# Windowed attention with its scores and attended values contracted over 64 rows instead of 128

**Trace summary.** How to read it: one execution, slowest core, us unless ns; L and a number is a source line. 1 busy time by engine, 2 the same in 40 slices (tenths; PEclk the granted TensorE clock), 3 DMA queues, 4 the chain that set the end, 5 groups by cost and what they waited for, 6 DMA issues and landing times.

```text
span 2174.6 us, 59059 instructions
## 1 busy us (share of the span) xinstructions
PE 1912.4 (88%) x23984; PEld 1231.2 (57%) x24176; DVE 1636.6 (75%) x2426; ACT 1318.4 (61%) x2295; POOL 1180.0 (54%) x1044
## 2 busy tenths in 40 slices
PE   5327799999999999999998999999999999878997
PEld 2103566666666666666665666656666666525775
DVE  4686777778778777878777877777777877547997
ACT  3133666776676666666676666766667666545443
POOL 3001666576555765557755677555675655302764
PEclk8658999999999999999999999999999999989999
DMA  3000454334544444434444443444434443210000
GB/s 119 0 0 10 106 140 100 96 94 106 132 99 98 99 114 133 99 92 103 104 118 106 104 103 97 107 129 99 99 91 108 104 100 94 65 50 1 1 1 20
DMA packets 110937, 187.11 MB, mean 86 GB/s; under 512 B 25679, under 2 KB 43725, under 8 KB 109773
## 3 DMA queue, kind: packets, MB, share of 16 engines
q1 hardware_dynamic: 110668, 183.32, 33.6%
HBM read 21.76 MB, written 1.05 MB: 10 GB/s over the span
## 4 chain that ended last, share of the span: by engine, by line
PE 56%; ACT 18%; DVE 13%; issue 6%; DMA 4%; SPq 2%; POOL 1%; another core or an unknown queue 0%; DVEq 0%; ACTq 0%; POOLq 0%
PE bank L523 9%; PE bank L534 8%; PE bank L467 6%; PE bank L494 6%; PE bank L442 4%; ACT arena L851 4%; DMA arena<-xres 3%; DVE arena L1219 3%; PE bank L444 3%; PE bank L443 3%; ACT arena L845 2%; PE bank L702 2%; PE bank L692 2%; ACT arena L826 2%; ACT arena L827 2%
## 5 line engine op out<-in xcount | busy, mean ns | idle before, releaser
L1219 DVE SCALAR_TENSOR_TENSOR arena<-bank,arena 128x512 f32<-128x512 f32 x768 | 516.0, 735 | 1.4 <-ACT arena L827 1.0
L1436 POOL TENSOR_TENSOR arena<-arena 128x512 f32<-128x512 f32 x192 | 244.0, 1271 | 454.1 <-ACT arena L827 454.1
L1446 POOL TENSOR_TENSOR arena<-arena 128x512 f32<-128x512 f32 x192 | 246.8, 1286 | 284.9 <-DVE arena L1219 284.9
L857 ACT ACTIVATE arena<-bank 128x512 f32<-128x512 f32 x192 | 114.7, 597 | 352.1 <-PE bank L523 352.1
L1233 DVE TENSOR_REDUCE arena<-bank 128x8 f32<-128x512 f32 x192 | 132.3, 689 | 244.2 <-remote 244.2
L523 PEld LDWEIGHTS bank<-arena 128*64 128x64 f32 x6144 | 198.3, 140 | 200.9 <-ACT arena L851 121.1
L523 PE MATMUL bank<-arena 128*64 128x64 f32 x6144 | 225.0, 227 | 52.5 <-ACT arena L851 52.5
L494 PEld LDWEIGHTS bank<-arena 128*32 128x32 f32 x12288 | 180.3, 110 | 147.4 <-issue 146.5
L1447 POOL TENSOR_TENSOR arena<-arena 128x512 f32<-128x512 f32 x192 | 257.4, 1340 | 0.0
L1227 DVE SCALAR_TENSOR_TENSOR arena<-bank,arena 128x1024 f32<-128x1024 f32 x192 | 233.8, 1218 | 16.8 <-POOL arena L1447 12.5
L1451 POOL TENSOR_TENSOR arena<-arena 128x512 f32<-128x512 f32 x192 | 200.5, 1044 | 63.8 <-DVE arena L1243 63.8
(11 more groups left out here) (242 smaller groups left out, 3674.0 us busy)
## 6 DMA issues: line engine op xcount, KB each, us to landing
arena<-arena SPq DMA_DIRECT2D x384, 128.0 KB, 2.3
arena<-arena SPq DMA_DIRECT2D x768, 64.0 KB, 2.0
arena<-arena SPq DMA_DIRECT2D x96, 384.0 KB, 3.4
arena<-in_wqkv SPq DMA_DIRECT2D x6, 1536.0 KB, 8.4
arena<-arena SPq DMA_DIRECT2D x96, 96.0 KB, 3.6
arena<-in_wo SPq DMA_DIRECT2D x6, 512.0 KB, 5.4
xraw<-xres SPq DMA_DIRECT2D x24, 128.0 KB, 3.2
arena<-xres SPq DMA_DIRECT2D x24, 128.0 KB, 3.2
```

Of the source, the lines that this page charges most:

```text
L1219: ins = dve.scalar_tensor_tensor(t4[:, o, :], bank[a][:, :], lp[:, pi // GROUPS // B, gain:gain + 1], rot_s[:, at_ + t, :], ALU.mult, ALU. ...
L1436: pool.tensor_tensor(sqs[:, i % 2, :], sqb[:, i % 2, 0, :], sqb[:, i % 2, 1, :], ALU.add).then_inc(p["sqadd"], 1)
L1446: pool.tensor_tensor(dst[:, 0, :], t4[:, 0, :], t4[:, 1, :], ALU.subtract)
```

**Starting point.**

- median of 3 runs: 2168.96 us (2164.8 to 2170.26)
- profiled execution, own time: 2176.45 us
- its span in the trace: 2174.6 us
- TensorE matmul busy: 1912.4 us, 88%
- VectorE busy: 1636.6 us, 75%
- ScalarE busy: 1318.4 us, 61%
- GpSimd busy: 1180.0 us, 54%
- mean share of the 16 transfer engines, 500 to 1500 us: 0.41 to 0.44
- granted TensorE clock, 500 to 1500 us: 0.98 to 1.00 of full speed

**Reference program.**

```python
def attn_layer(x, Wqkv, qs, ksc, Wo):
    qkv = x @ Wqkv
    q, k, v = jnp.split(qkv, 3, -1)
    ...
    q = l2norm(q) * qs
    k = l2norm(k) * ksc
    q = q * cos * scale + rotate_half(q) * sin * scale
    k = k * cos * inv + rotate_half(k) * sin * inv
    out = local_attention(q, k, v)
    return out @ Wo

def local_attention(q, k, v):
    ...
    sim = jnp.einsum('bhwie,bhwje->bhwij', bq, bk2) * QK_SCALE
    sim = jnp.where(mask, -jnp.finfo(sim.dtype).max, sim)
    attn = jax.nn.softmax(sim, -1)
    out = jnp.einsum('bhwij,bhwje->bhwie', attn, bv2)

for i in range(DEPTH):
    x = attn_layer(shift_tokens(x), Wqkv[i], q_scale[i], k_scale[i], Wo[i]) + x
    x = ffn_layer(shift_tokens(x), ln_g[i], ln_b[i], W1[i], b1[i], W2[i], b2[i]) + x
```

**Modification.** Scores: q is no longer spread over zeros. A head takes 64 rows (partitions 0 to 63 or 64 to 127), and the two heads of a pair of heads write to banks 5 and 6. The scores of both units of a pair are now done together in the first of its turns; a unit is now one head of each of the two pairs of heads over all 16 windows. Attended values: the 128 keys of a transposed block are contracted in two halves of 64 rows, into banks 4 and 2. Those banks are shared with the values, the norms and the transposes. The reciprocal norm goes to SBUF (`rn`) and is read from there. The staging of q and k is doubled, k goes out in eight transfers as q does, and scaling and placing are done one turn of the loop later. The feed-forward works in bank 7 alone, with its steps spread over other turns; its code is left out here, as is the loading of the output weights in another order of rows.

```diff
-FIRST, LAST = -4, NU + 2 * UNITS - 3
+FIRST, LAST = -4, NU + UNITS + 4
...
-        qbd = take(2 * 2 * 2 * T).rearrange("p (s p2 h t) -> p s p2 h t", s=2, p2=2, h=2)
+        qb = take(2 * 2 * T).rearrange("p (s p2 t) -> p s p2 t", s=2, p2=2)
         kb = take(2 * 2 * (WIN + T)).rearrange("p (s p2 t) -> p s p2 t", s=2, p2=2)
         vflat = take(2 * 2 * 4 * GD)
 
         vb = vflat.rearrange("p (s o m d) -> p s o m d", s=2, o=2, m=4)
-        qst = take(2 * T).rearrange("p (a t) -> p a t", a=2)
-        kst = take(2 * T).rearrange("p (a t) -> p a t", a=2)
+        qst = take(2 * 2 * T).rearrange("p (s a t) -> p s a t", s=2, a=2)
+        kst = take(2 * 2 * T).rearrange("p (s a t) -> p s a t", s=2, a=2)
+        rn = take(2 * T).rearrange("p (s t) -> p s t", s=2)
...
-        pts = take(4 * 2 * 128).rearrange("p (j k c) -> p j k c", j=4, k=2)
+        pts = take(4 * 128).rearrange("p (j c) -> p j c", j=4)
...
                 need(sp, p["scale_dve"], i + 1)
                 for pair in range(2):
-                    for a in range(2):
-                        if i % 2 == K:
-                            sp.dma_start(kb[64 * a:64 * a + 64, pi % 2, pair, WIN:], kst[64 * pair:64 * pair + 64, a, :]) \
-                                .then_inc(k_in, 16)
-                            continue
-                        for h in range(2):
-                            to, of = 64 * a + HALF * h, 64 * pair + HALF * h
-                            sp.dma_start(qbd[to:to + HALF, pi % 2, pair, h, :], qst[of:of + HALF, a, :]).then_inc(q_in, 16)
+                    for h in range(2):
+                        of = 64 * pair + HALF * h
+                        for a in range(2):
+                            to = 64 * h + HALF * a
+                            if i % 2 == K:
+                                sp.dma_start(kb[to:to + HALF, pi % 2, pair, WIN:], kst[of:of + HALF, pi % 2, a, :]) \
+                                    .then_inc(k_in, 16)
+                            else:
+                                sp.dma_start(qb[to:to + HALF, pi % 2, pair, :], qst[of:of + HALF, pi % 2, a, :]) \
+                                    .then_inc(q_in, 16)
...
+                n, u, i = un // UNITS, un % UNITS, un + 4
                 if u == 0 and 0 <= n + 1 < ROWS and n + 1:
                     shift_tokens(n + 1)
-                if 0 <= i - 1 < 2 * NG:
-                    place(i - 1)
-                if un % 2 and 0 <= pi + 1 < NG:
-                    shift_values(pi + 1)
-                if u == 1 and 0 <= n - 1 < ROWS:
+                if u == 2 and 0 <= n - 1 < ROWS:
                     shift_row(n - 1)
+                if 0 <= i - 2 < 2 * NG:
+                    place(i - 2)
+                if un % 2 == 0 and 0 <= un // 2 < NG:
+                    shift_values(un // 2)
...
             def norms(i):
+
                 need(pe, p["sqadd"], i + 1)
-                need(pe, p["scale_dve"], i)
+                need(pe, p["o_out"], min(i - 4, NU))
+                need(pe, p["log_act"], i)
                 pe.matmul(bank[2][:, :], blocks_s[:, :], sqs[:, i % 2, :], start=True, stop=True).then_inc(p["n2_mm"], 1)
...
-            def scores(un):
-                pi, hf = un // 2, un % 2
-                need(pe, p["sub_dve"], un)
-                if hf == 0:
-                    need(pe, k_in, 64 * (pi + 1))
-                    need(pe, q_in, 128 * (pi + 1))
-                first = un % UNITS % 2 == 0
+            def scores(pi):
+
+
+                need(pe, p["sub_dve"], 2 * pi)
+                need(pe, k_in, 128 * (pi + 1))
+                need(pe, q_in, 128 * (pi + 1))
                 for wl in range(UW):
-                    t0 = (hf * UW + wl) * WIN
                     at_ = 64 * slot(wl)
-                    for hd in range(GH):
-                        pe.matmul(bank[5][WIN * hd:WIN * hd + WIN, at_:at_ + 64],
-                                  qbd[:, pi % 2, hd // 2, hd % 2, t0:t0 + WIN],
-                                  kb[:, pi % 2, hd // 2, t0:t0 + 2 * WIN],
-                                  start=(wl == 0), stop=False)
-                pe.matmul(bank[5][:, :], identb[:, :], maskb[:, 0:512] if first else maskb[:, 512:1024],
-                          start=False, stop=True).then_inc(p["s_mm"], 1)
...
             def turn(un):
 
                 need(pe, p["norm_pool"], un + 1)
+                need(pe, p["log_act"], min(un + 5, 2 * NG))
                 need(pe, p["o_out"], un)
                 for j in range(4):
-                    mm = pe.transpose(bank[6][:, 128 * j:128 * j + 128],
+                    mm = pe.transpose(bank[2][:, 128 * j:128 * j + 128],
                                       probs[:, un % 2, 2 * j:2 * j + 2, :].rearrange("p w k -> p (w k)"), ident_s[:, :])
                 mm.then_inc(p["t_mm"], 1)
 
             def attend(un):
-                pi, hf = un // 2, un % 2
+
+
+                pi, h = un // 2, un % 2
                 need(pe, p["pt_out"], un + 1)
-                need(pe, p["v_out"], 2 * pi + 2)
+                need(pe, p["v_out"], min(un + 3, 2 * NG))
+                need(pe, p["o_out"], un)
                 need(pe, v_shifted[pi % 2], 32 * (pi // 2 + 1))
-
-
-                for pair in range(2):
-                    for j in range(4):
-                        for h in range(2):
-                            o = bank[6][64 * h:64 * h + 64, 256 * pair:256 * pair + 256] \
-                                .rearrange("p (m k o q) -> p m k o q", m=2, k=2, o=2)
-                            hd = 2 * pair + h
-                            mm = pe.matmul(o[:, j // 2, :, j % 2, :],
-                                           vb[:, pi % 2, 1 - j % 2, 2 * hf + j // 2, DH * hd:DH * hd + DH],
-                                           pts[:, j, :, WIN * hd:WIN * hd + WIN], start=True, stop=True)
+                for j in range(4):
+                    for x in range(2):
+                        at_ = 128 * x + 64 * (j // 2) + WIN * (j % 2)
+                        for k in range(2):
+                            rows = slice(64 * k, 64 * k + 64)
+                            for pair in range(2):
+                                hd, to = 2 * pair + h, WIN * (2 * pair + x)
+                                mm = pe.matmul(bank[(4, 2)[k]][64 * pair:64 * pair + 64, at_:at_ + WIN],
+                                               vb[rows, pi % 2, 1 - j % 2, 2 * x + j // 2, DH * hd:DH * hd + DH],
+                                               pts[rows, j, to:to + WIN], start=True, stop=True)
                 mm.then_inc(p["pv_mm"], 1)
...
             need(pe, z["cm_done"], B)
             for un in range(FIRST, LAST):
-                n, u, i, pi = un // UNITS, un % UNITS, un + 4, un // 2
-                if 0 <= un < NU:
-                    scores(un)
+                n, u, i = un // UNITS, un % UNITS, un + 4
+                if un % 2 == 0 and 0 <= un < NU:
+                    scores(un // 2)
                 if 0 <= i < 2 * NG:
                     project(i)
-                if 0 <= pi + 1 < NG:
-                    values(pi + 1, un % 2, min(max(n - (u < 6), 0), ROWS))
+                if 0 <= i - 1 < 2 * NG:
+                    norms(i - 1)
+                if 0 <= un + 1 < 2 * NG:
+                    values(un + 1)
+                between_values_and_turn(n, u)
                 if 0 <= un - 1 < NU:
                     turn(un - 1)
-                row_work(n, u)
+                between_turn_and_attend(n, u)
                 if 0 <= un - 1 < NU:
                     attend(un - 1)
-                if 0 <= i < 2 * NG:
-                    norms(i)
-                if u == 5 and 0 <= n - 1 < ROWS:
-                    gate(n - 1, 2)
+                behind_attend(n, u)
...
             def rnorm(i):
-
                 need(act, p["n2_mm"], i + 1)
+                need(act, p["rn_act"], i)
                 act.activation(lnb, bank[2][:, :], ACT.Ln, bias=floor, scale=LN_SCALE).then_inc(p["log_act"], 1)
                 need(act, p["log_act"], i + 1)
-                act.activation(bank[2][:, :], lnb, ACT.Exp, bias=consts[:, 3:4], scale=-0.5).then_inc(p["rn_act"], 1)
+                need(act, p["scale_dve"], i - 1)
+                act.activation(rn[:, i % 2, :], lnb, ACT.Exp, bias=consts[:, 3:4], scale=-0.5).then_inc(p["rn_act"], 1)
...
             def turned_out(un):
                 need(act, p["t_mm"], un + 1)
+                need(act, p["pv_mm"], un)
+                act.activation(pts, bank[2][:, :].rearrange("p (j c) -> p j c", j=4), ACT.Copy).then_inc(p["pt_out"], 1)
+
+            def heads_out(un):
+
+                kk = un % UNITS
+                need(act, p["pv_mm"], un + 1)
+                if kk == 0:
+                    need(act, p["y_mm"], un // UNITS)
                 for k in range(2):
-                    rows = slice(64 * k, 64 * k + 64)
-                    ins = act.activation(pts[rows, :, k, :], bank[6][rows, :].rearrange("p (j c) -> p j c", j=4), ACT.Copy)
```

(168 more changed lines are left out.)

80 lines of the change are left out of this document (38 added, 42 removed).

**Estimate beforehand.** Attention, about 1,680 of 2,169 us, was taken as bound by TensorE and waits between engines. A new loop of 19.1 us plus 1.2 contention, 20.3 against 17.5 per pair, gave +265 us less compression: 2,410 us, range 2,270 to 2,520.

**After the run.** Change in run time: +16.0%.

The changed kernel took 2518.16 us (median of 4 runs, 2504.14 to 2523.86) against 2169.61 us of the kernel before in the same comparison. The ratio is 1.160, 95% interval 1.155 to 1.166: 349 us slower.

What follows compares the result with a forecast made beforehand.

Steps and rivals of the forecast that it cites:

- The rival: Attention section, follow-up runs: 64-row tiles or shared banks cost the time; 2,400 us or more with the earlier order; chance not given.
- some compression: Attention section: an unsized amount taken off 96 pairs times 2.8 us, +265 us, to reach 2,410 us.
- The slack argument: From scaled q to scores: over 4 us of slack less a unit of 8.75 us is negative.
- The terms of the loop: Steps of the new loop per pair, from scores through VectorE work to q transfers: 19.1 us, 20.3 with contention.
- scores until the first maximum: Start of the loop: scores of both units of a pair, 1.5 us.
- two scalings: VectorE in the loop: two scalings, 2.4 us per pair, plus 1.2 us for contention with GpSimd.
- wait of the first rotation for the squares: In the loop: a wait for squares, 0.4 us per pair.
- row work: VectorE in the loop: row work, 1.1 us per pair.
- Contention on the scaling: Scaling with its factor from SBUF, beside GpSimd: may take 2.4 us; one in two gives +1.2 us per pair.
- TensorE's saving: Attention section: about 1 us less per unit; scores from 1.10 to near 0.6 us, attended values drop as well.

**Why the prediction was right.**

**The main cause.** The changed kernel is 349 us slower above all because scaling and placing q one turn later closes a loop: scores, masks and projection on TensorE, squares on ScalarE, rotation, second maximum and scaling of q on VectorE, eight transfers issued one after the other, scores. One cycle in the trace is 21.1 us, and a pair of units took 17.5 us before. Four runs carry this. The later order put alone into the kernel before, with its 128-row matmuls and its own banks, costs 255 us (2429.27 against 2174.35 us). The earlier order put back into the changed kernel, with the shifts of the values ahead of q in the queue, gives back 217 us (2300.78 us) with all 64-row tiles in place. Half the q transfers left out give 204 us in the changed kernel, and 8 us once the earlier order is back. The rival, that the tiles and the shared banks alone cost the time, expects no cost in the first of these, no gain in the second and none in the third. It keeps the rest: 131 us of the 349 remain with the loop opened.

**What was forecast and what came.** Forecast: 2,410 us in a range of 2,270 to 2,520, slower. Measured: 2518.16 us, at the upper edge; two of the four runs (2522.50 and 2523.86 us) lie above it, so that the median falls inside is in part luck. The pair was put at 20.3 us and took 21.1. From 96 pairs times 2.8 us "some compression" was taken off, for which no number was given; none came, 96 times 3.6 us is 346 us.

**The slack argument held.** It was read from three numbers of the trace before: the scaled q left VectorE at 1009.7 us, its transfers were done near 1017, the scores began at 1021.8. A slack of 4 to 5 us less a turn of 8.75 us is negative, so a wait had to appear at the scores: it did, 111 us in 1,000 us, in 36 of 48 pairs.

**The terms of the loop.** Means of the 48 pairs that begin between 500 and 1500 us, taken from the starts and ends of these instructions in the trace, with the forecast in brackets: scores until the first maximum 2.65 us (1.5), maxima and subtractions 2.6 (2.8), two scalings 3.0 (3.6 with the contention), wait of the first rotation for the squares 0.8 (0.4), rotation 2.6 (2.7), sums 0.8 (1.0), row work 0.9 (1.1), transfers 7.5 (7.2, though 5.60 and 2.0 us had been read for it), and 0.2 from the scaled q to the first issue. The term that was mis-sized is the first one. Every one of the 48 pairs had a wait before the first rotation, so the first maximum, subtraction and scaling on VectorE were never what held it up: the way from the scores to the rotation went over TensorE and ScalarE. It took 4.6 us (4.5 by the forecast's terms) where the granted clock was 1.00 and TensorE did not stop, as from 1458.15 to 1462.70 us. It took 6.7 us where the clock was 0.50, as from 1201.34 to 1208.07, and 6.0 in the mean.

Two things stretch it. The first is the clock. Of the 36 bursts of scores behind a wait for a transfer, 27 ran at a mean granted clock under 0.75, and none of the 12 others did. One burst of 128 took 1.98 us at 0.50 after a wait of 3.0 us, another 1.41 us at 1.00 with no wait before it. Six projection matmuls came 0.43 us apart at 0.51 and 0.23 us apart at 1.00. The mean granted clock of the whole run fell from 0.96 to 0.90. The prediction left the clock out; the fall has idle time as its forerunner here, so the loop also makes its own members slower. The second is stops of TensorE that no semaphore explains, 0.3 us a pair: in the cycle that began at 1223.60 us, at full clock, 1.58 of the 2.01 us that the rotation waited are such a stop, between the two masks.

**Contention on the scaling was real and half as large as assumed.** It used to read its factor from PSUM and took 1,214 to 1,225 ns. From SBUF it took 1,210 to 2,108 ns, 1,493 in the mean: 0.6 us a pair more, all of it in the scaling of q, and 1.2 had been put down. The Trainium skill ("SBUF — State Buffer", "SBUF: two separate sides") says that an operation of VectorE with two SBUF inputs and one of GpSimd that reads SBUF exclude each other for the whole instruction, and that whichever starts first keeps the port pair they share. The trace agrees but for a little overlap. A scaling that began at 1235.41 us, while GpSimd's normalising multiplication ran until 1236.33, took 1.99 us in place of 1.21; one wholly after the other would have been 2.13. In the kernel with the earlier order it is the other way round: the scaling began first, at 1226.23, and kept its 1.21 us, and the GpSimd subtraction that began at 1226.39 took 2.19 us in place of 1.27.

**TensorE's saving was a third of what was hoped for.** About 1 us a unit had been forecast, 0.5 of it from the scores. Scores fell from 1.03 us a unit (64 instructions in the chain) to 1.41 us for two units at the full granted clock, 0.33 us saved per unit. Behind a wait, at a granted clock of 0.50, two units took 1.98 us, and nothing was saved. Attended values hardly fell: 1.06 us against 1.08 to 1.15. They are now 64 instructions that move 32 columns each and load 64, where 32 moved 64 and loaded 64. By the Trainium skill ("TensorE: Matmul & The Clock Gate", "LDWEIGHTS (loading the stationary operand)") a load takes time by its columns and not by its rows. The trace agrees: a load of 64 columns took 140 ns from 128 rows and 134 ns from 64. By that rule the loading there doubled when the rows were halved, which would fit that half the streaming per instruction bought nothing; no run tried it apart.

**What else costs time.** With the loop opened, the changed kernel is still 131 us slower than before. TensorE is idle 0.70 us per unit more, which makes 135 us, less 16 us of busy time saved. The rows point at three places. The transposes now share a bank with the norms and start right after ScalarE's logarithm has read it (log until 1224.65 us, transposes at 1224.75): 39.5 us in 1,000. The norms wait 1.9 us about once a row, where the heads are copied out behind the GELU: 26.7 us. And bursts of scores break off in the middle for 0.3 to 5 us, with no semaphore wait inside them: 35.8 us in 27 stops. Each of these ended 1.1 to 1.6 us after a 16 KB packet of instructions had landed, and the bursts are now twice as long (128 matmuls with 128 loads, about what one packet brings), so TensorE seems to have run out of instructions. The first two are read from the order of the rows, the third from the packets, and none was tested by a run of its own. Nor was it tried whether the shared bank would allow the shallower order throughout: the earlier order was put back for scaling and placing alone.

**What to carry to other kernels.**

Before a stage is moved one turn later in a software pipeline, follow its result to the first reader and compare the slack there with a whole turn: here 4 to 5 us of slack stood against 8.75 us, and the deeper order alone cost 12%. Count a chain of transfers on one queue by its issue (eight took 4.9 to 6.1 us, then about 2 us to land) and see what stands behind it in that queue: two small transfers behind those eight were enough to close another loop, at 2603 us against 2301 us with the two put first. Matmul work saved on an engine that is about to wait for such a loop comes back as idle time, and here as a granted clock of 0.90 in place of 0.96.

**What the runs showed of the hardware that was not expected.**

- TensorE stopped inside an unbroken run of 128 score matmuls, between instructions that wait for no semaphore: 1.13 us after 57 of them in one case, 5.11 us after 111 in another, 35.8 us in 27 such gaps between 500 and 1500 us (the changed kernel with the earlier order and the shifts first). In all 27, and in all 10 such gaps of the changed kernel, a 16 KB packet of instructions ended 1.1 to 1.6 us before TensorE went on. In the longest it began only 2.7 us after the stop, in a stretch in which the transfer engines were 93% busy with other transfers. The bursts of 64 before the change show no such gap in that stretch. No run varied the supply of instructions, so the cause is read from these times and not proven.
- Halving the rows brought the spacing of the score matmuls from 16.1 ns (64 in 1.03 us) to 11.0 ns (128 in 1.41 us) at a granted clock of 1.00, a factor of 1.46. At 0.50 it was 15.4 ns (1.98 us), a factor of 1.40 and not 2, where the projection matmuls beside it went from 0.23 to 0.43 us.
- An operation of VectorE with both tensors in SBUF made a GpSimd subtraction that began 0.16 us later last 2.19 us in place of 1.27, with no change of its own time.
